# GpSimd gathers paced by TensorE's progress, and one-hots made a batch ahead, in a four-layer graph network

**Profile.** How to read it: one execution, slowest core, us unless ns; L and a number is a source line. 1 busy time by engine, 2 the same in 40 slices (tenths; PEclk the granted TensorE clock), 3 DMA queues, 4 the chain that set the end, 5 groups by cost and what they waited for, 6 DMA issues and landing times. The chain is left out here.

```text
span 6573.6 us, 97985 instructions
## 1 busy us (share of the span) xinstructions
PE 4682.9 (71%) x21541; PEld 3238.0 (49%) x21542; DVE 4091.3 (62%) x8902; ACT 3160.3 (48%) x9054; POOL 3547.6 (54%) x3656
## 2 busy tenths in 40 slices
PE   0699999999998756666666267777773367777770
PEld 0477777777776634444444244444442244444440
DVE  2466666666667553333333658888888678878888
ACT  0677777777772234444444144444443334444441
POOL 1145454455440027766665047777774177777753
PEclk9999999999995677777777678787776677878775
DMA  6333333333320034444443145555551155545442
GB/s 224 110 72 74 75 75 73 73 76 74 73 67 26 16 90 133 132 124 124 123 124 87 48 123 142 142 142 143 142 142 30 58 140 141 139 135 138 134 111 82
DMA packets 679075, 686.14 MB, mean 104 GB/s; under 512 B 458391, under 2 KB 546681, under 8 KB 676846
## 3 DMA queue, kind: packets, MB, share of 16 engines
q0 software_dynamic: 171984, 482.58, 26.4%
q1 hardware_dynamic: 384493, 181.43, 10.4%
q10 hardware_dynamic: 122336, 19.67, 1.7%
HBM read 625.13 MB, written 65.79 MB: 105 GB/s over the span
## 5 line engine op out<-in xcount | busy, mean ns | idle before, releaser
L938 POOL DMA_INDIRECT c0rows<-rows,c0idx x880 | 837.7, 952 | 850.2 <-DVE c0prod L1094 593.1
L965 ACT ACTIVATE c0selk<-c0sel,c0sh 128x128 f32<-128x128 f32 x3520 | 1076.6, 388 | 395.7 <-PE c0psA L1037 395.7
L732 POOL DMA_INDIRECT g1rows<-rows,g1idx x880 | 831.7, 945 | 538.1 <-issue 247.6
L1558 POOL DMA_INDIRECT g3rows<-sender_rows,g3idx x880 | 842.1, 957 | 416.6 <-issue 229.7
L1558 POOL DMA_INDIRECT g2rows<-sender_rows,g2idx x880 | 846.2, 962 | 378.8 <-issue 232.8
L765 PE MATMUL g1psA<-g1rows,g1sel 128*128 128x257 f32 x1760 | 562.6, 489 | 462.6 <-ACT g1sel L804 453.0
L842 DVE TENSOR_TENSOR acc<-acc,g1psA 128x257 f32 x880 | 372.3, 423 | 812.2 <-PE g1psA L765 738.3
L1037 PEld LDWEIGHTS c0psA<-c0prod,c0selk 128*128 128x128 f32 x5280 | 727.8, 191 | 45.4
L1037 PE MATMUL c0psA<-c0prod,c0selk 128*128 128x128 f32 x5280 | 731.1, 275 | 0.0
L765 PEld LDWEIGHTS g1psA<-g1rows,g1sel 128*128 128x128 f32 x1760 | 426.2, 252 | 585.3 <-issue 435.4
L1584 PE MATMUL g3psA<-g3rows,g3sel 128*128 128x272 f32 x1760 | 648.6, 507 | 14.9 <-DVE g3rows L1776 9.5
(11 more groups left out here) (408 smaller groups left out, 7760.2 us busy)
## 6 DMA issues: line engine op xcount, KB each, us to landing
g2bc<-dst_rows SPq DMA_DIRECT2D x55, 512.0 KB, 4.0
g3bc<-dst_rows SPq DMA_DIRECT2D x55, 512.0 KB
g1f<-in_edge_attr SPq DMA_DIRECT2D x83, 320.0 KB, 4.1
c0rows<-rows,c0idx POOLq DMA_INDIRECT x880
g1rows<-rows,g1idx POOLq DMA_INDIRECT x880, 2.8
g2rows<-sender_rows,g2idx POOLq DMA_INDIRECT x880
g3rows<-sender_rows,g3idx POOLq DMA_INDIRECT x880
rbf_steps<-prep_extra ACTq DMA_DIRECT2D x7, 1024.0 KB
```

The lines of the kernel that those rows point to most:

```text
L732: g.indirect_dma_start(rows[b][:, u, 0:D], None, k.table, bass.IndirectOffsetOnAxis(ap=idx[b][:, u:u + 1], axis=0)).then_inc(r_sem[b], 16)
L938: g.indirect_dma_start(rows[b][:, u, :], None, k.table, bass.IndirectOffsetOnAxis(ap=idx[b][:, u:u + 1], axis=0)).then_inc(g_sem[b], 16)
L965: ins = nc.scalar.activation(selk[:, q % 2, u, y, :], sel[b][:, 2 * q + u, :], ACT.Copy, scale=sh[b][:, 2 * q + u, y:y + 1])
L1558: g.indirect_dma_start(rows[b][:, u, 0:TW], None, k.sender_rows, bass.IndirectOffsetOnAxis(ap=idx[b][:, u:u + 1], axis=0)).then_inc(gas[b] ...
```

**Starting point.**

| what | value |
|---|---|
| time, median of 3 (lowest to highest) | 6577.92 us (6574.85 to 6577.96) |
| profiled execution: time, span | 6575.4 us, 6573.6 us |
| busy: PE, DVE, ACT, POOL | 71%, 62%, 48%, 54% |
| gathers, 880 in each layer, mean of one | 945 to 962 ns |
| window 165 to 1800 us (mostly c0): PE busy, granted clock | 1586.13 of 1635 us, 0.99 |
| window 5300 to 5700 us (g3): POOL instructions, PE clock | 318, 0.79 |
| PE idle before L765 in g1, ended by ACT g1sel L804 | 453.0 us |

**Task.**

```python
# layer 0 (per edge: weights of a small MLP times the sender's 4 x 64 values)
r = silu(edge_rbf @ M1); r = silu(r @ M2); r = silu(r @ M3); tpw = (r @ M4).reshape(-1, 4, C)
x0, x1 = up0[snd], up1[snd]
m0e = tpw[:, 0] * x0 * sh0[:, None] + tpw[:, 3] * einsum("ecx,ex->ec", x1, sh1) * inv3
m1e = tpw[:, 1][:, :, None] * x0[:, :, None] * sh1[:, None, :] + tpw[:, 2][:, :, None] * x1 * sh0[:, None, None]
msg0, msg1 = segment_sum(m0e, rcv), segment_sum(m1e, rcv)
# layer 1
sums = segment_sum((features @ W_src)[src], dst); rst = sums / maximum(deg, 1)
# layers 2 and 3
alpha = leaky_relu(a_src[src] + a_dst[dst] (+ a_edge)); ea = exp(alpha - segment_max(alpha)[dst])
out = segment_sum(xp[src] * (ea / segment_sum(ea)[dst])[:, :, None], dst)
```

**Patch.** In c0, a batch's gathers no longer start together: before each pair (u = 0, 2, 4, 6) GpSimd waits until TensorE has summed u steps of the batch before; the wait on `msg` stays. In g1, ScalarE makes the one-hots of batch t + 1 ahead of the copies of batch t; the first batch's are made before the loop. In g2 and g3, GpSimd waits before each four gathers for a further point of the loop: `dt` (differences turned back) of two batches before for the first four, then `zt`, `tb` and `cc` (scores turned, tile maxima turned, column maxima) of the batch before.

```diff
@@ aggregate (g1), ScalarE
             def body(t, b, i, left):
-                one_hot(t, b, i)
+                if not (isinstance(t, int) and t == NB2 - 1):
+                    one_hot(t + 1, (b + 1) % 4, i)
                 leave(t, b, i, left)
 
+            one_hot(0, 0, 0)
             eras(a, body)
@@ convolve (c0), GpSimd
             def gather(t, b, i):
                 g.wait_ge(i_sem[b], i * 16 + 16)
-                if later(i):
-                    g.wait_ge(S["msg"], (t - 1) * QB)
-                g.sem_inc(S["go"], 1)
+                reach(g, S["msg"], (t - 1) * QB)
                 for u in range(UC):
+                    if u % 2 == 0:
+                        reach(g, S["mm"], (t - 1) * UC + u)
+                        g.sem_inc(S["go"], 1)
                     g.indirect_dma_start(rows[b][:, u, :], None, k.table,
@@ gat (g2, g3), GpSimd
                 for u in range(U):
-                    if later(i) and u % 4 == 0:
-                        g.wait_ge(S["mm"], t * U + (u + 4 - 3 * U))
+                    if u % 4 == 0:
+                        if later(i):
+                            g.wait_ge(S["mm"], t * U + (u + 4 - 3 * U))
+                        if u:
+                            reach(g, S[(None, "zt", "tb", "cc")[u // 4]], t)
+                        else:
+                            reach(g, S["dt"], t - 1)
                         g.sem_inc(S["go"], 1)
                     g.indirect_dma_start(rows[b][:, u, 0:TW], None, k.sender_rows,
```

**Outcome.** Run time went up by 5.8%.

The changed kernel takes 6961.31 us (median of 8 runs, 6959.23 to 6967.13) against 6577.43 us before (8 runs): a ratio of 1.0585, 95% interval 1.0574 to 1.0597. It is 384 us slower, in the direction that was forecast and 11 us above the stated range.

The account below looks back on a forecast made before the run. The prediction took TensorE to bound the first layer and GpSimd's gathers to pace the second and attention layers. Its terms, +220 + 60 - 100 + 30 = +210 us, gave 6788 us, range 6640 to 6950 us.

Parts of the forecast that it names:

- The first layer's chain: First layer: last two gathers, released by the third sum, delay the next products; TensorE idles 2.0 us more per batch, +220 us.
- TensorE's clock in the first layer: First layer: with regular gaps TensorE's clock may fall from 0.99 towards 0.91 or less, about +60 us.
- The second layer: Second layer: TensorE no longer waits for one-hots made behind the copies, GpSimd's gathers set the pace, -100 us.
- The attention layers: Attention layers: new waits leave GpSimd about 5 us, landing, scores and transpose just fit; large broadcast loads delay landings, +30 us.
- The strongest other way: First layer: next products have more slack or spread gathers land sooner, so it keeps its pace; 6480 us; faster given 0.14.

**Why the prediction had the direction right and the size wrong.**

The main cause of the measured 384 us is the first layer (+355.6 us). There, after the change, the last two of a batch's eight gathers are released only by the third of the previous batch's four sums. VectorE's first products wait for all eight gathers, so that is too late for TensorE, which needs these products 4.9 us after the third sum. With the first layer's waits taken out alone the kernel took 6605.29 us; with the same number of waits, each asking for one pair of steps less, 6602.15 us (the kernel before: 6577.43 us; the changed kernel: 6961.31 us). The mechanism of the forecast was this one, and it holds. The sum was 210 us, the measured change 384 us, and the range ended 11 us too low. Term by term:

- **The first layer's chain: forecast +220 us, measured at most +276 us.** The forecast put 6.9 us from the third sum's end to the next batch's first sum against 4.9 us before; the trace shows 7.43 us in one batch and 7.41 on average. What was too small: the time from the sum's end to GpSimd's first gather (0.79 us, where 0.4 us stood for all wake-ups) and the landing of the last gather (3.08 us after its start, where 2.8 us was taken from another layer). Half a microsecond in each of 110 batches makes the 56 us.
- **TensorE's clock in the first layer: forecast +60 us, measured at least +80 us.** Before, TensorE was busy without a break at the full 2.4 GHz (granted clock 1.00). With a gap of some 2.2 us per batch the mean fell to 0.96, so for part of the time it ran at 1.2 GHz, and about as many matmuls took 1744 us in place of 1640 us. With four unused matmuls per batch filling most of the gap the clock was 1.00 again and the layer 79.5 us shorter, though it did more. The Trainium skill, "TensorE: Matmul & The Clock Gate", Part 1, says that the clock has two levels and that the higher one is given to an engine that has lately been busy; the trace agrees, 1.00 without gaps and 0.96 with them.
- **The second layer: forecast -100 us, measured -83 us.** The mechanism was right: TensorE no longer waits for one-hots (453.0 us before) and now waits for rows (308.9 us), and GpSimd's 880 gathers at 1.25 us each, 1100 us, fill the layer's 1108.3 us. No run put this part back alone; that it is the cause rests on the trace and on the layers being apart in time. The forecast scaled a stretch that was slower than the layer's mean; the layer was 1191.7 us long, not 1202.
- **The attention layers: forecast +30 us, measured +112 us. This is the step that failed.** It said that the new waits leave GpSimd 5 us between a batch's last gather and its transposed scores, and that landing in 2.8 us and 1.6 us of scores and transpose just fit; it left out the time from the transpose to the released gather. They did not fit. In the first attention layer the scores started 4.99 us after the last gather's start on average, their transpose began 1.26 us after that and took 0.43 us, and the released gather started 0.78 us after its end: 7.5 us, where GpSimd's own pace brings that gather after 6.25 us (five at 1.25 us). So a loop closed in every batch, from the transposed scores over twelve gathers, their landing and the next scores. In one of the longer batches it took 22.8 us and on average 21.5 us, where GpSimd's own pace gives 20.2 us (16 gathers at 1.264 us). With the waits of the fifth, ninth and thirteenth gather asking for one batch less, both layers were back at 1146.3 and 1175.8 us, from 1205.3 and 1228.8 us. The landing in 2.8 us was taken from the second layer, which has no 512 KB load in the same moment. The forecast did name landings delayed by such loads, and put 30 us on them; with the load cut to 32 KB, 80 of the 112 us came back. But the rows then still took 4.14 us to their scores on average. What makes up the rest of the late landing stays open.

This last term missed by 82 us, the first layer's two terms together by 76 us, and each of the two misses alone would have left the time inside the range.

The Trainium skill, "DMA: Bandwidth & Descriptors", section "Queues, rings and completion order", says of the DMAs that SyncE and ScalarE issue that the semaphore's increment lands only after every earlier write of its DMA engine, across the engine's queues. If it holds for GpSimd's gathers too, it would make them finish late beside a large load from another queue. The run with the small load shows that the load delays them (4.99 to 4.14 us), but cannot tell this from a plain sharing of the DMA engines. The Trainium skill, "Perfetto Trace Analysis", section "DMA Instruction — SWDGE (GPSIMD)", says that the profile ends such an instruction when its descriptors are written and not when the data has moved; the trace agrees, with 0.94 us for the gather's row and 3.08 us to its user.

The strongest other way that the forecast named, that the first layer has more slack and keeps its pace, is ruled out for the change as made: the next batch's first sum was due 4.9 us after the third sum and came after 7.43 us. It would have been right one pair of steps earlier, where the layer took 1701.7 us.

**What to carry to other kernels.**

A wait that paces a producer by its consumer's progress closes a loop, and its depth must cover the wake-up, every issue behind the last release, the landing and the first user's work. Here one pair of steps, or one batch, decided between 6961 and 6496 us with the same number of waits. Take the landing time from the very stage, from the producer's last start to the consumer's first: it was 3.07 us on average in the first layer and 4.99 us in the first attention layer, of which a large load made about 0.85 us. And when TensorE gets a regular gap, price the lower clock as well as the gap: it was over a fifth of the first layer's loss.

**What the runs showed of the hardware that was not expected.**

- GpSimd started a released gather 0.79 us after the end of the matmul that released it in the first layer, and 0.78 us in the attention layers (4701.62 to 4702.40), the signal that it gives before the gather included, where VectorE in the kernel before started its products 0.03 us after the same event (1007.92 to 1007.95). The profile models the ends of matmuls, so it is the difference of the two that counts.
- Gaps of about 2.2 us in batches of about 18 us (none longer than 2.6 us) were enough to lower TensorE's mean clock from 1.00 to 0.96, and 2 us of matmuls for nothing brought it back, which made the layer 79.5 us shorter.
- The last gather of a batch took 3.07 us on average from its start to its rows' first user in the first layer, 4.99 us in the first attention layer beside a 512 KB broadcast load, and 4.14 us there beside one of 32 KB. The load thus accounts for 0.85 of the 1.92 us between the two layers; GpSimd gathers there without a pause, and in the first layer two at a time.
